# A fused attention-side and expert block: low parts of shared weights made on GpSimd, and split products packed into fewer matmuls

### What does this kernel compute?

```python
def _smooth_quant_linear(x, w):
    amax_x = jnp.max(jnp.abs(x), axis=0)
    amax_w = jnp.max(jnp.abs(w), axis=0)
    s = jnp.sqrt(jnp.maximum(amax_x, EPS) / jnp.maximum(amax_w, EPS))
    xs, ws = x / s, w * s
    x_scale = max(abs(xs), axis=-1) / 127        # and w_scale likewise
    return round(xs / x_scale) @ round(ws / w_scale).T * x_scale * w_scale.T
...
h = _smooth_quant_linear(xe, guw)
gate, up = jnp.split(h, 2, axis=-1)
x = x + tanh(g_xattn) * _smooth_quant_linear(silu(gate) * up, dw)
...
x2 = _layernorm(x).reshape(-1, 512)
logits = jnp.einsum('th,eh->te', x2, gate_w)                  # 16 experts
topk_w, topk_idx = jax.lax.top_k(softmax(logits), 2)
expert_out = silu(buf @ w_gate) * (buf @ w_up) @ w_down       # per expert, I = 352
sh = (silu(x2 @ ws_gate) * (x2 @ ws_up)) @ ws_down            # IS = 704
x = x + tanh(g_ffn) * (y + sh)
```

### What does the change do?

The low parts of the shared expert's weights (`split_gu_lo`, `split_d_lo`) are computed by GpSimd in place of VectorE, at new places in its list. The router weight's high and low parts lie side by side in one tile of 32 columns, so that one weight load and two matmuls per chunk give both sets of rows; the sum of the two sets is taken while the logits are turned, by a matmul with `fold`, two stacked identities, in place of a transpose. For the last shared chunk (64 rows) the low part of the hidden values is written to partitions 64 to 127 under the high part, and the rows of `s_down` are loaded twice, so that one matmul over 128 partitions sums high x high and low x high, and a second one over 64 partitions adds high x low. The lists of all engines are in a new order, with other counts of dummy matmuls.

```diff
-    gate_hi = place(cur, "gate_hi", [P, C, E], R32)
-    gate_lo = place(cur, "gate_lo", [P, C, E], R32)
+    gates = place(cur, "gates", [P, C, 2, E], R32)
+    fold = place(cur, "fold", [P, E])
...
-            sp.dma_start(raw_sd[0:SREST, MFULL, :], s_down[MFULL * P:IS, :]).then_inc(sd_in, 16)
+            for at in (0, SREST):
+                sp.dma_start(raw_sd[at:at + SREST, MFULL, :], s_down[MFULL * P:IS, :]).then_inc(sd_in, 16)
...
+            pool.tensor_tensor(fold[0:2 * E, :], ident[0:2 * E, 0:E], ident[0:2 * E, E:2 * E], ALU.add).then_inc(masks_ready, 1)
...
+            def split_gu_lo(c):
+
+                pool.wait_ge(sgu_hi, c + 1)
+                pool.tensor_tensor(sw_lo[:, c, :], raw_sgu[:, c, :], sw_hi[:, c, :].bitcast(F32),
+                                  ALU.subtract).then_inc(sgu_lo, 1)
+
+            def split_d_lo(k):
+
+                pool.wait_ge(sdn_hi, k + 1)
+                if k == 0:
+                    pool.tensor_tensor(sd_lo[:, 0:MFULL, :], raw_sd[:, 0:MFULL, :], sd_hi[:, 0:MFULL, :].bitcast(F32),
+                                      ALU.subtract).then_inc(sdn_lo, 1)
+                else:
+                    pool.tensor_tensor(sd_lo[0:SREST, MFULL, :], raw_sd[0:SREST, MFULL, :],
+                                      sd_hi[0:SREST, MFULL, :].bitcast(F32), ALU.subtract).then_inc(sdn_lo, 1)
+
             norm_a(0)
             root_a(0)
             norm_a(1)
             scale_w(0)
             norm_a(2)
+            split_gu_lo(0)
             norm_a(3)
+            split_gu_lo(1)
+            split_gu_lo(2)
+            split_gu_lo(3)
+            split_d_lo(0)
             root_b(0)
+            split_d_lo(1)
+            root_a(1)
             scale_w2(0)
-            root_a(1)
             scale_w(1)
...
-                    act.activation(sd_hi[0:SREST, MFULL, :], raw_sd[0:SREST, MFULL, :], ACT.Copy).then_inc(sdn_hi, 1)
+                    act.activation(sd_hi[:, MFULL, :], raw_sd[:, MFULL, :], ACT.Copy).then_inc(sdn_hi, 1)
...
-            def split_gu_lo(c):
-
-                dve.wait_ge(sgu_hi, c + 1)
-                dve.tensor_tensor(sw_lo[:, c, :], raw_sgu[:, c, :], sw_hi[:, c, :].bitcast(F32),
-                                  ALU.subtract).then_inc(sgu_lo, 1)
...
-                dve.tensor_tensor(sh_hlo[0:k, n % RING, :], sh_hid[0:k, n % 2, :], sh_hhi[0:k, n % RING, :].bitcast(F32),
+                dst = sh_hlo[:, n % RING, :] if m < MFULL else sh_hhi[SREST:P, n % RING, :]
+                dve.tensor_tensor(dst, sh_hid[0:k, n % 2, :], sh_hhi[0:k, n % RING, :].bitcast(F32),
                                   ALU.subtract).then_inc(sh_lo, 1)
...
-                dst = fill_b(unit_b(b, B_LG))[0:E, :]
+                dst = fill_b(unit_b(b, B_LG))[0:2 * E, :]
                 for c in range(C):
-                    last = three(dst, gate_hi[:, c, :], gate_lo[:, c, :], xt_hi[b % 2][:, :, c, :], xt_lo[b % 2][:, :, c, :],
-                                 c == 0, c == C - 1)
+                    both = gates[:, c].rearrange("p k e -> p (k e)")
+                    pe.matmul(dst, both, xt_hi[b % 2][:, :, c, :], start=(c == 0), stop=False)
+                    last = pe.matmul(dst, both, xt_lo[b % 2][:, :, c, :], start=False, stop=(c == C - 1))
...
-                    last = pe.transpose(dst[:, j * E:(j + 1) * E], line_b[0:E, j * P:(j + 1) * P], ident[0:E, 0:E])
+                    last = pe.matmul(dst[:, j * E:(j + 1) * E], line_b[0:2 * E, j * P:(j + 1) * P], fold[0:2 * E, :], start=True, stop=True)
...
-                last = three(ps_d[:, k, :], sh_hhi[0:rows, n % RING, t], sh_hlo[0:rows, n % RING, t],
-                             sd_hi[0:rows, m, :], sd_lo[0:rows, m, :], m == 0, m == MS - 1)
+                if m < MFULL:
+                    last = three(ps_d[:, k, :], sh_hhi[:, n % RING, t], sh_hlo[:, n % RING, t],
+                                 sd_hi[:, m, :], sd_lo[:, m, :], m == 0, False)
+                else:
+                    pe.matmul(ps_d[:, k, :], sh_hhi[:, n % RING, t], sd_hi[:, m, :], start=False, stop=False)
+                    last = pe.matmul(ps_d[:, k, :], sh_hhi[0:SREST, n % RING, t], sd_lo[0:SREST, m, :], start=False, stop=True)
...
```

More of the change, by code:

```diff
@@ L474, in _ @@
             norm_a(2)
+            split_gu_lo(0)
             norm_a(3)
+            split_gu_lo(1)
+            split_gu_lo(2)
+            split_gu_lo(3)
+            split_d_lo(0)
             root_b(0)
+            split_d_lo(1)
+            root_a(1)
             scale_w2(0)
-            root_a(1)
             scale_w(1)
             norm_b(0)
+            root_a(2)
             root_b(1)
-            root_a(2)
             scale_w2(1)
@@ L485, in _ @@
             norm_b(1)
+            root_a(3)
             root_b(2)
-            root_a(3)
             scale_w2(2)
@@ L816, in _ @@
             shared_hi(0, 1, 3)
-            shared_silu(1, 0, 0)
+            shared_hi(0, 1, 4)
             copy_sb(2)
-            shared_hi(0, 1, 4)
+            shared_hi(0, 1, 5)
+            copy_s(3)
             quant_g(2)
@@ L1392, in _ @@
             amax_w(2, 1)
+            gate_up(1)
+            amax_w(2, 2)
             x_lo(0, 0)
             x_lo(0, 1)
-            gate_up(1)
+            amax_w(2, 3)
             x_lo(0, 2)
             x_lo(0, 3)
-            amax_w(2, 2)
-            amax_w(2, 3)
             amax_x(2, 0)
+            amax_x(2, 1)
+            amax_x(2, 2)
             top_two(0)
             amax_w2(1, 0)
-            amax_x(2, 1)
+            count(0)
             amax_w2(1, 1)
-            amax_x(2, 2)
+            amax_x(2, 3)
+            amax_g(1, 0)
+            ratio_a(2)
             shared_hid(0, 0, 0)
-            amax_g(1, 0)
             amax_g(1, 1)
             ratio_b(1)
-            amax_x(2, 3)
-            ratio_a(2)
+            smooth_a(2)
+            shared_lo(0, 0, 0)
             smooth_b(1)
-            count(0)
-            shared_lo(0, 0, 0)
-            smooth_a(2)
             shared_hid(0, 0, 1)
+            token_parts(0)
+            shared_lo(0, 0, 1)
             shared_hid(0, 0, 2)
-            shared_lo(0, 0, 1)
             scale_g(1)
@@ L1436, in _ @@
             stats_b(1)
-            dequant_a(2, 0)
             shared_lo(0, 0, 4)
             shared_hid(0, 1, 0)
+            dequant_a(2, 0)
+            shared_lo(0, 0, 5)
+            shared_hid(0, 1, 1)
             dequant_a(2, 1)
             dequant_a(2, 2)
+            x_lo(1, 0)
             dequant_a(2, 3)
-            shared_lo(0, 0, 5)
-            x_lo(1, 0)
-            shared_hid(0, 1, 1)
+            x_lo(1, 1)
+            amax_w(3, 0)
             gate_up(2)
-            x_lo(1, 1)
             x_lo(1, 2)
-            amax_w(3, 0)
+            x_lo(1, 3)
             amax_w(3, 1)
             amax_w(3, 2)
-            x_lo(1, 3)
-            amax_w(3, 3)
             shared_lo(0, 1, 0)
             shared_hid(0, 1, 2)
+            shared_lo(0, 1, 1)
+            amax_w(3, 3)
             amax_x(3, 0)
@@ L1459, in _ @@
             slot_rows(0)
+            sum_shared(0, 0)
+            add_table(0)
             amax_x(3, 1)
-            shared_lo(0, 1, 1)
+            amax_x(3, 2)
             shared_hid(0, 1, 3)
-            add_table(0)
-            amax_x(3, 2)
-            sum_shared(0, 0)
             amax_w2(2, 0)
+            amax_w2(2, 1)
+            amax_x(3, 3)
             shared_lo(0, 1, 2)
-            amax_w2(2, 1)
-            shared_hid(0, 1, 4)
+            ratio_a(3)
             amax_g(2, 0)
-            token_parts(1)
             amax_g(2, 1)
             ratio_b(2)
-            amax_x(3, 3)
+            smooth_a(3)
             shared_lo(0, 1, 3)
             smooth_b(2)
-            ratio_a(3)
+            shared_hid(0, 1, 4)
             shared_hid(0, 1, 5)
-            count(1)
-            smooth_a(3)
+            scale_x(3)
             scale_g(2)
@@ L1483, in _ @@
             w2_steps(2)
+            x_steps(3)
             shared_lo(0, 1, 4)
+            shared_lo(0, 1, 5)
+            count(1)
+            w_steps(3)
+            token_parts(1)
+            dequant_b(2, 0)
             shared_hid(1, 0, 0)
[L1486 to L1489, removed]
+            dequant_b(2, 1)
+            dequant_b(2, 2)
             shared_hid(1, 0, 1)
-            dequant_b(2, 1)
-            w_steps(3)
-            dequant_b(2, 2)
             dequant_b(2, 3)
+            shared_lo(1, 0, 0)
+            sum_shared(0, 1)
+            shared_lo(1, 0, 1)
             add_x(2)
             stats_b(2)
-            shared_lo(1, 0, 0)
-            shared_lo(1, 0, 1)
             shared_hid(1, 0, 2)
+            dequant_a(3, 0)
+            shared_lo(1, 0, 2)
             shared_hid(1, 0, 3)
-            shared_lo(1, 0, 2)
-            sum_shared(0, 1)
-            dequant_a(3, 0)
             dequant_a(3, 1)
             dequant_a(3, 2)
+            shared_lo(1, 0, 3)
+            shared_hid(1, 0, 4)
             x_lo(2, 0)
@@ L1566, in _ @@
```

(232 more changed lines are left out.)

258 lines of the change are left out of this document (101 added, 157 removed).

### What does the profiler show before the change?

The page is one execution under the profiler, slowest core; times in us unless marked ns, Lnnn a source line. Parts: engine busy times, 40 slices in busy tenths (PEclk is TensorE's granted clock), DMA queues, the critical chain, the costliest instruction groups (busy, mean ns, idle before and its releaser), DMA issues.

```text
span 605.2 us, 10381 instructions
## 1 busy us (share of the span) xinstructions
PE 563.4 (93%) x3975; PEld 477.7 (79%) x3975; DVE 417.6 (69%) x761; ACT 295.6 (49%) x460; POOL 142.6 (24%) x150
## 2 busy tenths in 40 slices
PE   5978889999999999999978999999999999999980
PEld 2545457987897798888858899999999999999970
DVE  3889887997789675567626766656656666655684
ACT  3094673576147533452226555565566665562110
POOL 2340510411032102010123222223322220007782
PEclk9999999999999999999989999999999999999995
DMA  7920130013001400011091677777776676744785
GB/s 271 384 85 1 36 113 27 2 50 125 1 2 36 148 19 1 1 69 49 18 351 59 213 219 254 244 250 246 251 223 226 212 221 218 255 157 135 212 288 200
DMA packets 45380, 88.88 MB, mean 147 GB/s; under 512 B 4240, under 2 KB 24720, under 8 KB 44320
## 3 DMA queue, kind: packets, MB, share of 16 engines
q1 hardware_dynamic: 40224, 71.61, 34.5%
q0 software_dynamic: 5120, 16.78, 9.2%
HBM read 71.60 MB, written 16.78 MB: 146 GB/s over the span
## 4 chain that ended last, share of the span: by engine, by line
PE 63%; DVE 15%; POOL 6%; DMA 5%; ACT 5%; issue 4%; POOLq 0%; SPq 0%; DVEq 0%; ACTq 0%
PE ps_gu L1707 11%; PE ps_gu L1708 11%; PE ps_gu L1709 11%; PE ps_d L1707 7%; PE ps_d L1709 6%; PE ps_d L1708 6%; POOL got L530 5%; PE ps_a L1931 2%; PE ps_d L1728 2%; DMA got<-expert_out_scratch,slot_col 2%; DMA w<-in_ctx 2%; DVE ps_a L1089 2%; DVE xn L1111 1%; PE ps_a L1796 1%; PE ps_a L1728 1%
## 5 line engine op out<-in xcount | busy, mean ns | idle before, releaser
L1707 PE MATMUL ps_gu<-ex_xhi,w_hi 128*128 128x256 f32 (+1 forms) x480 | 137.0, 285 | 1.3 <-DVE w_lo L1312 1.3
L1708 PE MATMUL ps_gu<-ex_xlo,w_hi 128*128 128x256 f32 (+1 forms) x480 | 135.1, 281 | 0.0
L1709 PE MATMUL ps_gu<-ex_xhi,w_lo 128*128 128x256 f32 (+1 forms) x480 | 134.6, 280 | 0.0
L1707 PEld LDWEIGHTS ps_gu<-ex_xhi,w_hi 128*128 128x128 f32 (+1 forms) x480 | 86.2, 180 | 6.4 <-issue 5.3
L1708 PEld LDWEIGHTS ps_gu<-ex_xlo,w_hi 128*128 128x128 f32 (+1 forms) x480 | 86.1, 179 | 1.2
L1709 PEld LDWEIGHTS ps_gu<-ex_xhi,w_lo 128*128 128x128 f32 (+1 forms) x480 | 86.3, 180 | 0.0
L1707 PE MATMUL ps_gu<-xt_hi,sw_hi 128*128 128x256 f32 x264 | 78.5, 297 | 0.7 <-DVE sh_hid L1285 0.7
L1708 PE MATMUL ps_gu<-xt_lo,sw_hi 128*128 128x256 f32 x264 | 74.4, 282 | 0.0
L1709 PE MATMUL ps_gu<-xt_hi,sw_lo 128*128 128x256 f32 x264 | 74.4, 282 | 0.0
L1312 DVE TENSOR_TENSOR w_lo<-raw_gu,w_hi 128x1408 fp32r<-128x1408 f32 x36 | 58.2, 1617 | 0.6 <-PE ps_d L1728 0.6
L501 POOL DMA_INDIRECT xg<-x2n_scratch,idx_col x32 | 49.4, 1543 | 17.6 <-POOL idx_col L497 12.7
(11 more groups left out here) (213 smaller groups left out, 1121.9 us busy)
## 6 DMA issues: line engine op xcount, KB each, us to landing
raw_gu<-in_L_ffn_w_gate SPq DMA_DIRECT2D x16, 704.0 KB, 4.4
raw_gu<-in_L_ffn_w_up SPq DMA_DIRECT2D x16, 704.0 KB, 5.7
raw_d<-in_L_ffn_w_down SPq DMA_DIRECT2D x16, 512.0 KB, 7.3
expert_out_scratch<-eo SPq DMA_DIRECT2D x16, 512.0 KB, 7.4
w<-in_fside_BxS2xS SPq DMA_DIRECT2D x4, 1024.0 KB, 5.3
x2n_scratch<-y SPq DMA_DIRECT2D x4, 1024.0 KB, 3.9
out<-x SPq DMA_DIRECT2D x8, 512.0 KB, 4.3
x<-in_x SPq DMA_DIRECT2D x1, 3072.0 KB, 16.7
```

Of the source, the lines that this page charges most:

```text
L1707: pe.matmul(dst, a_hi, b_hi, start=start, stop=False)
L1708: pe.matmul(dst, a_hi, b_lo, start=False, stop=False)
L1709: return pe.matmul(dst, a_lo, b_hi, start=False, stop=stop)
```

### What were the times without the change?

| what | value |
|---|---|
| median of 3 runs (lowest to highest) | 605.57 us (605.43 to 607.76) |
| the profiled execution's own time | 606.93 us |
| its span in the trace | 605.2 us |
| TensorE matmul busy | 563.4 us (93%) |
| TensorE weight loads busy | 477.7 us (79%) |
| VectorE busy | 417.6 us (69%) |
| ScalarE busy | 295.6 us (49%) |
| GpSimd busy | 142.6 us (24%) |

### What was expected?

VectorE was taken to set the pace until about 90 us, TensorE later. From 605.6 us, 10 for fewer matmuls and 3.5 for the move to GpSimd came off: about 592 us, range 585 to 600.

### Faster or slower?

Run time went down by 1.2%.

The changed kernel takes 598.58 us (median; 597.22 to 599.84), the kernel before 605.9 us beside it: a ratio of 0.9878, 95% interval 0.9849 to 0.9907, or 7.3 us less. The forecast was 592 us, within 585 to 600. Direction and range held; the gain is about half of the 13.6 us forecast.

The account below looks back on a forecast made before the run.

Parts of the forecast that it names:

- Packing: Logits and last shared chunk, in TensorE's stretch: 28 fewer matmuls, 10.9 us by count, about 10 us expected to show.
- The move to GpSimd: VectorE's stretch, until about 90 us: over 9 us of subtractions leave VectorE for GpSimd; 3.5 us counted as gain.
- The two steps that had a price: Fewer matmuls in TensorE's stretch, about 10 us, and subtractions moved from VectorE to GpSimd, 3.5 us.
- the price per matmul: Logits and last shared chunk: each removed matmul of 512 columns saves its duration, 391 ns; 28 x 0.39 = 10.9 us.
- The durations: GpSimd's subtractions, estimated by length: 3.1 us for each of four, 5.7 and 1.1 for the last two, some 19 us.
- the step that work off VectorE's list leaves VectorE free: Before root_b: VectorE, rid of over 9 us, is done earlier and waits for root_b; GpSimd's queue frees near 56 to 57 us.
- The strongest way to the other side: First stretch: GpSimd needs twice the estimate per element, root_b slips some 18 us, time about 611 us; slower had 0.06.

### Why the prediction had the direction right and the size wrong

The measured gain of 7.3 us is made of three parts, each measured by a run. The main one is the new order of the lists, which the prediction gave no price: with the lists alone (packing undone, subtractions on VectorE) the kernel took 600.43 us, 5.4 under the 605.8 us of before. Packing on top of them took it to 596.37 us, another 4.1. The move to GpSimd brought it back up to 598.58 us, a loss of 2.2. (The ratios to before, 0.9857 and 0.9878, have intervals that overlap; the ranges of the times, 596.16 to 597.02 and 597.22 to 599.84 us, do not.)

That the time fell into the forecast range is luck. The two steps that had a price come to 4.1 - 2.2 = 1.9 us where 13.5 were forecast; without the 5.4 us of the lists, which had none, the kernel would have taken some 604 us (an estimate from these parts), above the range of 585 to 600.

*Packing: forecast 10 us, measured 4.1* (2.8 where the subtractions stayed on GpSimd). The step that failed is the price per matmul. The forecast counted 28 matmuls of 512 columns at their duration, 0.39 us. Where TensorE is the limit a matmul costs the time from its start to the next one's start, and the trace has 0.23 us there (277.10 to 277.33 us). The Trainium skill says the same in "TensorE: Matmul & The Clock Gate", Part 2: the next matmul is taken up while the one before still drains, so the latency is not the price in a stream; the trace agrees, with 0.23 beside 0.39 us. And a term was left out: the matmul with `fold`, which replaces the transpose of the logits, runs as eight instructions in 1.06 us per batch where the transposes took 0.42 as four. By these rows packing is worth 28 x 0.23 - 4 x 0.64 = 3.9 us, beside 4.1 measured.

*The move to GpSimd: forecast 3.5 us less, measured 2.2 us more* (0.9 more where the packing was undone). The durations were well estimated: 3.15, 6.61 and 1.26 us for the three kinds of subtraction, beside 3.1, 5.7 and 1.1 (the middle one took 5.57 us where VectorE did not hold it up). The forecast had VectorE done early and waiting for root_b, the square root that the next step needs, which stands behind the subtractions in GpSimd's list; it saw that list free near 56 to 57 us, and it was free at 58.29. What failed is the step that work off VectorE's list leaves VectorE free. While GpSimd ran a subtraction, VectorE's tensor-scalar instructions and those with two SBUF inputs stood until it ended: w_step_a, four elements, took 2.84 us in place of 0.17, and recip_w_b, two elements, 2.75. TensorE, left 2.93 us without work by the first of these and 2.01 us by the second, ran in the profiled execution at a granted clock of 0.92 on average from 15 to 40 us and 0.88 from 40 to 65. So s_rs_b, the first instruction that takes the root up, came at 60.94 us, where it came at 58.93 with the subtractions on VectorE.

With the first subtraction moved behind the next norm, w_step_a was back at 0.17 us, but GpSimd then worked from 39.10 to 58.20 us without a pause, the hold fell on ratio_b (5.30 us), and s_rs_b came at 60.70: the time did not improve (599.65 us). The forecast saw a wait for GpSimd's list at this root; it did not see that VectorE's own instructions would be held. How the 2.2 us divide between the list, which lets the root start at 58.29 us at the earliest, and the holds is not shown: no run puts root_b ahead of the largest subtraction.

*The lists: forecast nothing, measured 5.4 us.* They were taken as neutral. By the trace of the kernel with the lists alone the gain lies in two stretches: from the gather of the first tokens to expert 1 (28.3 to 24.4 us) and from the last up product of the experts to the end (21.2 to 17.5). In the first, the loads of expert 1's weights began 1.9 us after the gather in the kernel before and lay across it, so that TensorE waited 3.80 us; with the new order it waits 0.45. Making those loads wait for the gather in the kernel before cut the wait to 1.20 us, yet only 1.9 us were left at expert 1's first matmul, and the timed runs showed no difference (ratio 0.9999, 0.9974 to 1.0025). Moving one call of TensorE's list in the kernel before, so that the loads began later, won about 1.5 us (604.31 us; ratio 0.9975, 0.9957 to 0.9993). So the collision is real, and is not by itself what the lists won. The shorter end has two parts: the first gather of results comes 5.0 to 5.1 us after the last expert's eviction begins, where it came 6.6 to 7.0 us after it, and the gathers take 45.7 to 45.8 us from the first issue to the last, where they took 47.8 to 48.2. All five kernels with the new lists show this and none of the three with the old ones. The five also share the second load of the last `s_down` rows, and no run separates the two: this part of the cause stays open.

*The strongest way to the other side*, GpSimd at twice the estimated time per element, the root 18 us late and 611 us in all, did not come about; its path, the next step behind GpSimd's list, did, with the root 2.4 us later than with the subtractions on VectorE.

### What carries over to other kernels?

Price a matmul in a stream by the distance between starts, and look at what a packing adds: the fold by float32 matmuls in place of transposes gave back 2.6 of its 6.4 us here. Before work is moved to GpSimd, list VectorE's tensor-scalar instructions and those with two SBUF inputs that will run beside it, however short: each can be held for the rest of the GpSimd instruction, and if it lies on a chain, the chain gets no shorter. A new order of lists is a change of its own and wants a price of its own, above all where transfers start against a gather.

### What did the runs show of the hardware?

Some VectorE instructions between SBUF tiles were held to the end of the GpSimd instruction under way, for up to 5.30 us (two elements): tensor-scalar instructions (w_step_a, recip_w_b) and such with two SBUF inputs (gated, ratio_b). Others were not: reductions from PSUM ran at 0.69 us, a reciprocal from SBUF to SBUF at 0.17 beside the subtraction that held ratio_b, and batch-norm statistics (bn_a, from SBUF) at 0.69, their time elsewhere too, beside GpSimd's 128x2048 product (28.62 us in the changed kernel). GpSimd was held in turn: rstd_a took 2.28 us in the kernel before, beside a subtraction on VectorE, and 1.01 in the changed one. The Trainium skill, "GPSIMD Engine Reference", section 8 (Key points), names contention on shared SBUF interfaces for VectorE instructions in a two-port mode or with two SBUF inputs. The trace agrees for those with two SBUF inputs, and the runs add how long; in which mode the tensor-scalar instructions ran no trace here shows.

Waits of the same length gave different clocks for TensorE, each in one profiled execution. With the lists alone it waited 2.43 us at 51.30 us, and the granted clock from 40 to 65 us was 0.93 on average; with the subtractions on VectorE it waited 2.44 us at 52.03 us, and the clock stayed at 1.00. The four transposes of gated that follow took 1.12 and 0.66 us:

```profile
51.30 0.63 PE L1731 MATMUL ps_a<-ident,w 128*128 128x128 f32 x4 [2.43 <-DVE amax_w_a L1029]
...
52.34 1.12 PE L1731 MATMUL ps_d<-ident,gated 128*128 128x128 f32 x4
```

```profile
52.03 0.63 PE L1731 MATMUL ps_a<-ident,w 128*128 128x128 f32 x4 [2.44 <-DVE amax_w_a L1029]
...
53.07 0.66 PE L1731 MATMUL ps_d<-ident,gated 128*128 128x128 f32 x4
```

In the changed kernel, after a wait of 2.93 us, eight matmuls took 2.07 us and the six dummy matmuls behind them 2.77, where the kernel before took 1.16 and 1.46: the clock was at 1.2 GHz and not 2.4. With the packing undone, after a wait of 2.95 us, the eight kept their 1.16 us and the six behind them took 2.71: the clock fell there too, one group later.

Neighbouring matmuls whose weights differ in height, 128 rows and 64, start 0.32 to 0.42 us apart and not 0.23, with packing (283.19, 283.51, 283.93) and without it at the edges of the tile (289.55 to 289.87; the first of the new height is as far from the one behind it, 288.98 to 289.31).
